# A two-layer graph network on one core: the node phase reordered by halves, K/V stored ahead of q, GpSimd's additions moved behind its gathers

**Trace summary.** How to read it: one execution, slowest core, us unless ns; L and a number is a source line. 1 busy time by engine, 2 the same in 40 slices (tenths; PEclk the granted TensorE clock), 3 DMA queues, 4 the chain that set the end, 5 groups by cost and what they waited for, 6 DMA issues and landing times.

```text
span 937.6 us, 31448 instructions
## 1 busy us (share of the span) xinstructions
PE 839.9 (90%) x8561; PEld 753.6 (80%) x8562; DVE 781.3 (83%) x2601; ACT 534.8 (57%) x1423; POOL 656.7 (70%) x684
## 2 busy tenths in 40 slices
PE   3369999999999999999888399999999999999985
PEld 2259999999999999999767288888787777878772
DVE  8478888888888888888667799999999999999963
ACT  4345555555556555655434576666666666666551
POOL 9477777777777777777620577777777777777770
PEclk9679999999999999999989599999999999999998
DMA  6645555455555545454100122222222222222111
GB/s 115 193 108 120 121 119 122 118 120 120 120 119 120 120 119 116 119 114 105 47 1 20 32 48 49 47 44 44 45 45 44 45 44 45 44 45 45 44 28 38
DMA packets 149443, 73.82 MB, mean 79 GB/s; under 512 B 109413, under 2 KB 137682, under 8 KB 149402
## 3 DMA queue, kind: packets, MB, share of 16 engines
q1 hardware_dynamic: 127961, 40.37, 19.3%
q0 software_dynamic: 21440, 32.95, 14.5%
HBM read 69.06 MB, written 4.14 MB: 78 GB/s over the span
## 4 chain that ended last, share of the span: by engine, by line
PE 40%; POOL 30%; issue 13%; DVE 10%; ACT 2%; DMA 2%; DVEq 1%; POOLq 1%; SPq 1%; ACTq 0%
POOL kv L577 30%; PE ps_spare L746 14%; PE ps_sum L813 7%; PE ps_edge L704 7%; DVE acc L1587 2%; PE ps_sum L719 2%; PE ps_edge L901 2%; PE ps_spare L775 2%; DVE ff_space L1532 2%; PE ps_spare L763 1%; DVE columns L1532 1%; PE ps_node L728 1%; DVE cen L1251 1%; DVE stat L1250 1%; DVE stat L1257 1%
## 5 line engine op out<-in xcount | busy, mean ns | idle before, releaser
L577 POOL DMA_INDIRECT kv<-kv_table,idx x338 | 325.8, 964 | 112.0 <-issue 94.2
L577 POOL DMA_INDIRECT kv<-h_table,idx x312 | 298.7, 957 | 123.7 <-issue 94.2
L901 PE MATMUL ps_edge<-kv_sb,ff_space 125*128 125x192 bf16 x1300 | 117.3, 248 | 18.0 <-ACT kv_sb L1163 10.7
L901 PEld LDWEIGHTS ps_edge<-kv_sb,ff_space 125*128 125x128 bf16 x1300 | 109.2, 99 | 29.0 <-DVE ff_space L1532 11.7
L1587 DVE TENSOR_TENSOR acc<-acc,ps_sum 64x128 f32 x416 | 118.8, 286 | 16.1 <-issue 3.0
L1182 ACT ACTIVATE apart<-iota_w,minus_rel 128x128 bf16<-128x128 f32 x416 | 131.3, 386 | 0.0
L901 PE MATMUL ps_edge<-kv_sb,columns 125*128 125x192 bf16 x1300 | 116.0, 246 | 8.0 <-DVE columns L1532 8.0
L901 PEld LDWEIGHTS ps_edge<-kv_sb,columns 125*128 125x128 bf16 x1300 | 107.9, 98 | 18.4 <-DVE columns L1532 12.7
L1206 ACT ACTIVATE vals<-prod 128x256 f32<-128x256 f32 x104 | 43.3, 417 | 135.0 <-DVE prod L1621 135.0
L704 PE MATMUL ps_edge<-qwin,spread 128*128 128x64 f32 x832 | 106.2, 271 | 14.7 <-DMA qwin<-q_table 14.4
L704 PEld LDWEIGHTS ps_edge<-qwin,spread 128*128 128x128 f32 x832 | 101.8, 193 | 15.9 <-issue 14.7
(11 more groups left out here) (260 smaller groups left out, 1429.3 us busy)
## 6 DMA issues: line engine op xcount, KB each, us to landing
drow<-rel_table SPq DMA_DIRECT2D x104, 128.0 KB
qwin<-q_table SPq DMA_DIRECT2D x416, 32.0 KB
ea<-in_eaT SPq DMA_DIRECT2D x416, 16.0 KB
kv<-kv_table,idx POOLq DMA_INDIRECT x338
kv<-h_table,idx POOLq DMA_INDIRECT x312
idx<-in_srcg SPq DMA_DIRECT2D x208, 2.0 KB
kv_table<-kv_sb SPq DMA_DIRECT2D x1, 728.0 KB
q_table<-q_sb SPq DMA_DIRECT2D x1, 700.0 KB
```

The costliest lines, as they stand in the source:

```text
L577: pool.indirect_dma_start(out=kv[b][:, j, 0:width], out_offset=None, in_=table, in_offset=bass.IndirectOffsetOnAxis(ap=idx[b][:, j:j + 1], ...
L901: last = nc.tensor.matmul(bank[:, 0:PIECES3 * D], hot[b // BATCH][:, t, (b % BATCH) * P:(b % BATCH + 1) * P], h_pieces[:, t, :, :].rearran ...
```

**Timings so far.**

- Median of 3 executions: 945.65 us (944.78 to 948.14)
- The profiled execution, its time: 939.4 us
- Its span in the trace: 937.6 us
- TensorE busy: 839.9 us, 90%
- VectorE busy: 781.3 us, 83%
- GpSimd busy: 656.7 us, 70%
- ScalarE busy: 534.8 us, 57%
- TensorE idle or thin: 0 to 66 us (node phase and start) and 466 to 530 us (between the edge phases)

**Task.**

```python
h = relu(layernorm(x))                        # no gain, no bias
xn = layernorm(h) * g + b
Q, K, V = xn @ w_q, xn @ w_k, xn @ w_v        # 4 heads of 16
a = exp((Q[dst] * K[src]).sum(-1) / 4)        # per edge and head
out = segment_sum(V[src] * a, dst) / (segment_sum(a, dst) + 1e-16)
h = h + out @ w_o
h = h + relu(layernorm(h) @ ff1_w + ff1_b) @ ff2_w + ff2_b
x = x + h
h = relu(layernorm(x))
m = relu(h[src] + edge_attr @ We.T + be)
h = h + segment_sum(m, dst)
x = x + relu(h @ W1.T + b1) @ W2.T + b2
```

**Change tried.** The normalization's steps are ordered by half; the first half's transposes are all emptied by ScalarE, whose square of the second half falls between them; K and V leave PSUM ahead of q in the second half and have semaphores of their own; q's stores wait until K/V's have landed; the edge attributes' first loads move to the end of the first edge phase. The source numbers of the first two batches are repeated over the partitions in the node phase (new jobs "own"). The pieces of x get a buffer of their own. The first 50 one-hots are made in runs, with one 8-column memset in PSUM after every second one. GpSimd's multiplication of h and its additions to x come after its K/V gathers. The source numbers' bf16 parts are made by GpSimd as rounded value and rest.

```diff
-ORDER = [("xnT", 0, "AV"), ("qkv", 0, "AV"), ...
+ORDER = [("own", 0, "A"), ("own", 1, "A"), ("xnT", 0, "A"), ("qkv", 0, "AV"), ...
-WARM_UPS = {"xnT": 2, ...
+WARM_UPS = {"xnT": 4, "picks": 5, ...
-        sq = q_sb
+        sq = [q_sb, kv_sb[:, :, 0:D], q_sb, q_sb]
-        h_pieces = kv_sb[:, :, :].bitcast(BF16)[:, :, 0:PIECES3 * D].rearrange("p t (k d) -> p t k d", d=D)
+        h_pieces = sb("h_pieces", [NP, NT, PIECES3, D], BF16)
...
@@ sync: stores @@
             for piece, ts in enumerate(PIECES):
-                sp.wait_ge(emptied_act, n_act)
-                sp.wait_ge(emptied_dve, n_dve)
+                sp.wait_ge(kv_kept_act, engines.count("A"))
+                sp.wait_ge(kv_kept_dve, engines.count("V"))
                 by_nodes(sp, dram_nodes(kv_table, ts), sbuf_nodes(kv_sb, ts), kv_stored, ts)
-                if piece == 0:
-                    sp.wait_ge(rel_stored, 16)
-                    load_rows(range(RING // 2))
-            by_nodes(sp, dram_nodes(q_table, range(NT)), sbuf_nodes(q_sb, range(NT)), q_stored, range(NT))
...
-            load_rows(range(RING // 2, RING))
+            sp.wait_ge(kv_stored, 16 * node_dmas(PIECES))
+            for ts in HALVES:
+                by_nodes(sp, dram_nodes(q_table, ts), sbuf_nodes(q_sb, ts), q_stored, ts)
+            sp.wait_ge(rel_stored, 16)
+            load_rows(range(2))
...
             for b in range(RING):
                 load_windows(b, b, lambda: None)
+                load_rows(range(b + 2, min(b + 3, RING)))
@@ gpsimd @@
-            for half, ts in enumerate(HALVES):
-                pool.wait_ge(centred, norm_events(0, half))
-                nc.gpsimd.tensor_tensor(x_sb half, x_sb half, rows_sb ..., ALU.add).then_inc(x_biased, 1)
...
+            pool.wait_ge(kv_stored, 16 * node_dmas(PIECES))
+            rounds(pool, gather_kv)
             pool.wait_ge(scales_made, 1)
             nc.gpsimd.tensor_tensor(h_sb[:, :, :], h_sb[:, :, :], ..., ALU.mult).then_inc(h_scaled, 1)
-            pool.wait_ge(kv_stored, 16 * node_dmas(PIECES))
-            rounds(pool, gather_kv)
+            pool.wait_ge(h_scaled, 1)
+            for half, ts in enumerate(HALVES):
+                ...
+                nc.gpsimd.tensor_tensor(x_sb half, x_sb half, rows_sb ..., ALU.add).then_inc(x_biased, 1)
@@ tensor, before the transposes; and at the start of the edge phase @@
+            pe.wait_ge(src_parts_made, 3)
+            for k in range(2):
+                own_sources(k, bank_of("own", k)[0:NP, 0:len(OWN0) * P]).then_inc(bank_filled, 1)
...
                 if first:
-                    expand(0, 0, True)
-                    pe.wait_ge(src_parts_made, 1)
-                    for n in range(3):
-                        repeat_own(n, n == 0)
                     for b in range(-3, 0):
                         pick(0, b + 4, True, False)
+                        if b == -3:
+                            repeat_own(2, True)
...
+                    expand(0, 0, True)
@@ vector, after the second half's q, K and V @@
+            hots = [(0, t) for t in range(NT)] + [(1, t) for t in range(NT)]
+            def first_one_hots(count):
+                for slot, t in hots[0:count]:
+                    make_hot_own(slot, [t])
+                    if t % 2:
+                        nc.vector.memset(between_hots[:, (slot * NT + t) // 2 * 8:(slot * NT + t) // 2 * 8 + 8], 0.0)
+                del hots[0:count]
+            dve.wait_ge(emptied_act, NUMBERS["own", 1][1])
+            first_one_hots(3)
+            for k in range(PIECES3 - 1):
+                for half in range(2):
+                    leave_x(k, half)
+                    first_one_hots(5)
+            first_one_hots(2 * NT)
```

More of the change, by code:

```diff
@@ L54 @@
 PAIRED = ("qkv", "attn", "ff1", "z1", "out")
-WARM_UPS = {"xnT": 2, "last sums": 3, "sums": 1, "xn2T": 2, "last sums 1": 1, "z1": 1}
+WARM_UPS = {"xnT": 4, "picks": 5, "last sums": 3, "sums": 1, "xn2T": 2, "last sums 1": 1, "z1": 1}
 assert TILES % G == 0 and GROUPS % RING == 0 and NP * NT == N and RING == 2 * BATCH and G == POOLED + 1
@@ L96, in side_of @@
     return block_of(ts) % 2
-JOBS = {"xnT": TBLOCKS, "qkv": QBLOCKS, "sums": TBLOCKS, "mT": TBLOCKS, "attn": TBLOCKS, "xn2T": TBLOCKS,
+JOBS = {"own": [(half, HALVES[half]) for half in range(2)], "xnT": TBLOCKS, "qkv": QBLOCKS, "sums": TBLOCKS, "mT": TBLOCKS, "attn": TBLOCKS, "xn2T": TBLOCKS,
         "ff1": FF1_JOBS, "ff2": TBLOCKS,
         "h1T": TBLOCKS, "z1": TBLOCKS, "out": TBLOCKS}
-ORDER = [("xnT", 0, "AV"), ("qkv", 0, "AV"), ("xnT", 1, "AV"), ("qkv", 1, "AV"),
+ORDER = [("own", 0, "A"), ("own", 1, "A"), ("xnT", 0, "A"), ("qkv", 0, "AV"), ("xnT", 1, "AV"), ("qkv", 1, "AV"),
          ("sums", 0, "V"), ("sums", 1, "V"), ("mT", 0, "A"), ("mT", 1, "A"), ("attn", 0, "V"), ("attn", 1, "V"),
@@ L189, in norm_events, with scale_events @@
 def norm_events(n, piece):
+    if n < 2:
+        return 2 * piece + n + 1
     return sum(len(pieces) for pieces in NORMS[:n]) + piece + 1
+def scale_events(n, piece):
+    return sum(len(pieces) for pieces in NORMS[1:n]) + piece + 1
 def build(nc, x, srcg, dstT, dstrow, eaT, wqkv, wo, ff1w, ff1b, ff2w, weT, w1T, w2T, cols, rows,
@@ L430, in _ @@
                 by_nodes(sp, sbuf_nodes(x_sb, ts), dram_nodes(x, ts), x_landed[half], ts)
+            sp.dma_start(src_i, srcg[:, :, :].rearrange("g p j -> g (p j)")).then_inc(src_landed, 16)
             sp.dma_start(dst_rows[:, :, :], dstrow[:, :, :]).then_inc(dst_rows_landed, 16)
+            for b in range(RING):
+                sp.dma_start(idx[b][:, :], srcg[b]).then_inc(idx_landed[b], 16)
             sp.dma_start(dstT_i[:, :], dstT[:, :]).then_inc(dst_landed, 16)
             sp.dma_start(base_i[:, :], dstT[0:1, :].partition_broadcast(P)).then_inc(dst_landed, 16)
[L434 to L438, removed]
+            sp.wait_ge(consts_made, 1)
+            sp.dma_start(q_table[N:N + P, :], zeros[:, :]).then_inc(q_stored, 16)
             sp.wait_ge(rel_made, 1)
@@ L500, in _ @@
                 sp.dma_start(idx[b][:, :], srcg[b]).then_inc(idx_landed[b], 16)
+                for j in range(G):
+                    sp.dma_start(ea[b][j * EC:(j + 1) * EC, :], eaT[b, 0:EC, j, :]).then_inc(ea_landed[b], 16)
             for piece, ts in enumerate(NORMS[3]):
@@ L653, in transposes @@
                 for k, (ts,) in jobs_of(name, half):
-                    pe.wait_ge(normed, -len(NORMS[0]) + norm_events(norm, max(i for i, piece in enumerate(NORMS[norm])
-                                                             if piece.start < ts.stop)))
+                    pe.wait_ge(normed, scale_events(norm, max(i for i, piece in enumerate(NORMS[norm])
+                                                              if piece.start < ts.stop)))
                     bank = bank_of(name, k)
@@ L683, in by_columns, with own_sources @@
                                 last.then_inc(bank_filled, 1)
+            def own_sources(batch, target):
+                for i, a in enumerate(OWN0):
+                    for k in range(2):
+                        last = nc.tensor.matmul(target[:, i * P:(i + 1) * P],
+                                                ident_b[0:GROUPS, bass.ds(batch * BATCH + a, 1)
+                                                        ].to_broadcast([GROUPS, NP]),
+                                                src_parts[:, k, :], start=(k == 0), stop=(k == 1))
+                return last
             pe.wait_ge(consts_made, 1)
-            pe.wait_ge(squared, norm_events(1, 0))
+            pe.wait_ge(src_parts_made, 3)
+            for k in range(2):
+                own_sources(k, bank_of("own", k)[0:NP, 0:len(OWN0) * P]).then_inc(bank_filled, 1)
             keep_warm(WARM_UPS["xnT"])
-            pe.wait_ge(weights_landed, 16 * WEIGHT_DMAS)
             for half in range(2):
                 transposes("xnT", half, cen, 1)
+                pe.wait_ge(qkv_weights_landed, 16 * QKV_WEIGHT_DMAS)
                 by_columns("qkv", half, xnT_halves, "xnT", wqkv_wide, 3 * D)
@@ L724, in repeat_own @@
                 if not first:
[L725 to L732, removed]
+                    pe.wait_ge(distance_own_made, batch - 2)
+                own_sources(batch, src_rows_own).then_inc(src_rows_own_made, 1)
             def pick(r, b, first, last):
@@ L981, in _, with relu_x @@
             fetch_sqrt()
-            for half, ts in enumerate(HALVES):
+            def relu_x(half):
+                ts = HALVES[half]
                 act.wait_ge(centred, norm_events(0, half))
                 nc.scalar.activation(sbuf_nodes(h_sb, ts), sbuf_nodes(cen, ts), ACT.Relu).then_inc(unscaled_made, 1)
-                squares(0, half)
-            act.wait_ge(variance_ready, norm_events(0, 0))
+            relu_x(0)
+            squares(0, 0)
             squares(1, 0)
+            relu_x(1)
@@ L989, in _, with own_distance, split_x @@
+            squares(0, 1)
             deviations(1, 0)
[L990 to L994, removed]
```

(97 more changed lines are left out.)

133 lines of the change are left out of this document (69 added, 64 removed).

**Effect.** About level: a run takes 0.29% less time than it did.

Over 20 executions each, the changed kernel takes 943.34 us (941.34 to 945.16) and the kernel before 945.99 us (942.32 to 948.69): ratio 0.9971, 95% interval 0.9961 to 0.9982. The forecast was 939.0, that is 6.5 us less; the change took away 2.65. That is 0.29%, within the half per cent to which the prediction gave a chance of 0.27.

What follows compares the result with a forecast made beforehand. The prediction took GpSimd's K/V gathers to bound the first edge phase, with TensorE caught up by its end. The first gather starting 6.5 us earlier gave 945.65 - 6.5 = about 939.0 us, range 934.0 to 943.5.

Steps and rivals of the forecast that it cites:

- the gathers set the end of the first edge phase: First edge phase: the last links are GpSimd's 338 K/V gathers, so starting them earlier moves the phase's end.
- TensorE stays off the path: First edge phase: TensorE's selections should begin near 39 us, some 14 us earlier, so TensorE doesn't set the end.
- the price of a gather: First edge phase: 320 gathers between 60 and 470 us took 1.266 us each; the sum had no term for a change.
- 4 us from last copy to landing: Before the first gather: an estimated 4 us from K/V's last PSUM copy to landing, with only K/V ahead in the queue.
- the copies: Node phase: K/V's last PSUM copy comes about 2.5 us forward by the half-by-half order, 0.3 more by K before q.
- 29.2 us: Forecast start of the first K/V gather, 6.5 us earlier than 35.64 us.
- 0.73: Queue before the first gather: size in MB given for the first half's K/V, with 0.75 MB for the rest.
- Cost little: GpSimd's moved additions (2.9 + 5.0 us) fall into its 11.65 us of idle time behind the last gather.
- The rival named in the prediction: Collisions stretch 25 gathers by 0.3 us and the tail by 2: gives back 9.5 us, ends at 948.6; slower 0.05.

**Why the prediction was wrong: a gain of 2.65 us where 6.5 were forecast.**

The time, 943.34 us, lies just inside the forecast range (934.0 to 943.5); the direction was right and the size was not.

**The outcome's cause.** The first gather starts earlier, by more than was forecast, and about 5 us of that are given back behind it, most of them by slower gathers on GpSimd. The ledger compares two executions near their medians: one of the changed kernel at 942.84 us, and one of the old program at 945.46 us (with a buffer added that nothing uses; its median was 945.97, as without it). K/V gathers are those of the first edge phase, h gathers those of the second.

| stretch | old, us | changed, us | difference |
|---|---|---|---|
| to the first K/V gather | 40.77 | 33.00 | -7.77 |
| first to last K/V gather (338) | 428.35 | 430.11 | +1.76 |
| to the first h gather | 58.58 | 59.56 | +0.98 |
| first to last h gather (312) | 392.90 | 395.22 | +2.32 |
| to the end | 23.00 | 23.01 | +0.01 |
| sum | 943.60 | 940.90 | -2.70 |

The sum, -2.70, is near the measured -2.65. It is one pair of executions: other traces of the old kind had the first gather at 35.64 us (the kernel before) and 37.48 (with K/V stored ahead of q). The +0.98 between the phases is no sure cost of the change: that stretch took 57.6 to 60.0 us in five traces with the changed GpSimd program and 58.4 to 60.3 in six without.

**Right: the gathers set the end of the first edge phase.** With 10.2 us of GpSimd's own work put between K/V's stores and the first gather, the changed kernel took 953.7 us, 10.4 more. "One for one" is not shown: the last gather began 14.3 us later in that trace, whose execution was 12.0 us longer, and TensorE's first selection was 8.8 us late too.

**Right: TensorE stays off the path.** With its first selection put back from 36.8 to 51.1 us the time rose by 1.4 us (0.9 by the ratios to the kernel before), with the first gather 1.1 us later in that trace. So 14 of TensorE's 16 us are worth about 1 us, and TensorE's delay can't have made the 10.4 us above.

**Wrong: the price of a gather, taken to stay the same.** The prediction let an earlier first gather move the phase's end by as much, and its sum had no term for the pace of 650 gathers. In all five traces with the changed GpSimd program a gather of the second edge phase, which the change doesn't touch, takes 956 to 962 ns, in all six that lack it 947 to 951, and the 312 gathers take 394.6 to 395.3 us against 391.7 to 392.9: 2.5 us more on average. The K/V gathers from the eighth on take 1.8 us more on average (leaving out one old trace that had K/V stored ahead of q and was slower than any of the changed ones). With GpSimd's work put back as before and all else of the change kept, the two runs of gathers were 2.3 and 2.9 us shorter than in the changed kernel. So the pace costs 4.3 to 5.2 us of the 6.5 that were forecast. Excluded by runs: the rings' places in SBUF (new buffer allocated last: 956 ns; unused buffer in the old kernel: 951), the multiplication and additions behind the gathers (that move alone in the old kernel: 947), and what the change does outside GpSimd (all of it, with GpSimd's work as before: 949). Left over in GpSimd's program are mainly the three steps on the source numbers, 1.2 us near the start. That these do it is by exclusion; they weren't put into the old kernel alone, nor was a mere shift of GpSimd's later instructions, and why either would slow gathers 900 us later stays open.

**Mis-sized: "4 us from last copy to landing", and the copies.** The prediction named 26.98 us as the start of the last K/V copy, but that row is the last but one; the last begins at 27.63 and ends at 28.04. Its 29.2 us come out only from that end (28.0 - 2.8 + 4). In the changed kernel the last copy ended at 26.33, 1.7 us sooner, where the order by halves and K/V ahead of q were forecast to bring 2.8; of the 1.7, 1.55 are there already when TensorE's transposes begin (15.89 instead of 17.44). From the copy's end to the first gather it took 6.67 us, not 4 (7.60 before). Its parts can be read from SyncE, whose queue issued the last K/V store by 28.04 us and then waited for all of them to land before it issued q's:

```profile
25.75 2.29 SPq L413 DMA_DIRECT2D kv_table<-kv_sb  x3
32.15 1.44 SPq L413 DMA_DIRECT2D q_table<-q_sb  x3
```

So K/V had landed by 32.15, 5.8 us after the last copy, and the first gather began another 0.85 us later. The DMA engines weren't full in that time. Stretches of 1 us of the changed kernel, the last two columns DMA share and GB/s:

```profile
27.00:28.00 1.00, 1.00 (x3) 0.38 (x2) 1.00 (x3) 1.00 (x2) 0.00 (x0) 1.00 0.89 287
28.00:29.00 1.00, 1.00 (x4) 0.48 (x3) 1.00 (x6) 0.30 (x1) 0.00 (x0) 1.00 0.46 123
29.00:30.00 1.00, 1.00 (x4) 0.28 (x2) 1.00 (x5) 0.37 (x1) 0.00 (x0) 1.00 0.32 78
30.00:31.00 1.00, 0.35 (x1) 0.00 (x0) 1.00 (x6) 0.53 (x1) 0.00 (x0) 1.00 0.30 102
31.00:32.00 1.00, 0.00 (x0) 0.00 (x0) 1.00 (x6) 0.50 (x1) 0.00 (x0) 1.00 0.13 51
```

With q out of the way the queue runs thin for 4 us while the gathers still wait. Putting K/V ahead of q buys little in time: that order alone in the old kernel took 946.9 us (0.9997, 0.998 to 1.0015), and the old order in the changed kernel cost 0.8 us, though its trace had 2.2 us more between copy and gather. The Trainium skill, "Perfetto Trace Analysis", section "DMA Instruction — HWDGE (DVE, Sync)", says that the last descriptor waits for the write's confirmation, which can delay the semaphore when the target is HBM; the thin tail agrees with it, but no run here parts that wait from the transfer. A smaller slip: the first half's K/V are 0.81 MB in its two stores, not 0.73.

**Missed: what the work ahead of the gathers costs, and what one trace can't show.** "Cost little" may be right of the additions behind the gathers, but what they cost ahead of them was taken as nothing, since GpSimd was idle there. With the multiplication of h and the additions moved behind the gathers and nothing else changed, the old kernel took 943.3 us (0.9977, 0.9958 to 0.9997): as much as the whole change gained, though the interval reaches down to 0.3 us. Two traces show a way: VectorE's scaling of the second half takes 0.96 us if it begins 0.02 us ahead of GpSimd's addition and 2.72 us if it begins 0.02 us behind. The first trace of before was of the lucky kind, so a forecast from it couldn't see the term. By the Trainium skill, "SBUF — State Buffer", section "Who interferes with whom", a VectorE operation with two SBUF inputs and a GpSimd operation that reads SBUF exclude each other, and the first to issue holds the port; the 0.96 and 2.72 us agree with that.

This collision isn't the whole of the 7.77 us. They split into 1.7 us by which the changed kernel's copies end sooner even than in the lucky trace, 1.8 by the collision, 2.0 by TensorE's slower products in the old execution (eight in 1.28 us, against 0.65), and 2.2 between the last copy's end and the first gather (8.87 and 6.67 us). The products were slow in three of five traces with the old node phase and in none with the changed one, so they may be part of the gain; no run parts them from the rest. That the earlier start came out beyond the forecast 6.5 us is luck: the forecast took its start from a trace that had neither the collision nor the slow products, and sized both of its own terms too large.

The rival named in the prediction, collisions of one-hots with the first gathers, is small as the change stands: seven gaps between the first eight gathers sum to 10.34 us (33.00 to 43.34), in both traces of the old program to 9.48, a loss of 0.9 us, which lies in the +1.76 of the ledger. It can be large: with the first gather moved to 43.12 us it lasted 6.99 us, until VectorE's one-hots ended. The small PSUM writes were not tried alone.

**What to carry to other kernels.**

Where one engine issues hundreds of like operations back to back, its cost per operation is a term of the sum: multiply the smallest change in it by the count, compare it in a stretch that the edit doesn't touch, and ask for it after any edit of that engine's program. Here 8 ns a gather, over 650 gathers, took back more than half of an earlier start of 7.8 us. Work on GpSimd in "idle" time isn't free if VectorE's critical operations lie beside it; look at which of the two begins first, and move it behind the long run. A profiled execution 6.6 us below its kernel's median is no base for a forecast of 6.5: take the start of the bounding chain from more than one execution.

**What the runs showed of the hardware.**

- A gather by indirect DMA on GpSimd in the second edge phase takes 947 to 951 ns on average plus a gap of 0.30 us; with another program ahead of it on the same engine 956 to 962 ns, 900 us later still.
- GpSimd and VectorE held each other up in both directions: VectorE's cast of 104x128 took 3.15 us beside a GpSimd memset of 3.12 us (15.41 to 18.56; the memset 15.36 to 18.48), and a gather took 6.99 us beside VectorE's one-hots.
- Eight of TensorE's products in the first half (64x192, float32) took 1.28 us or more in two traces of the old kind, 0.65 to 0.72 in the first one and 0.72 to 0.75 in the changed kernel, with a granted clock of 1.00, the upper level of 2.4 GHz, in the rows of all four. With two more filling products ahead the old kernel had the same slow pace, 1.28 us for eight, where its rows show 0.50, the lower level of 1.2 GHz: from 24 to 27 us, after TensorE had stood idle for 2.69 us. So in two traces the rows' clock doesn't tell the slow products from the fast; what slowed those was not settled.
